# Keys and values produced transposed, and first-tile scores that stream 128 columns instead of 256

### What is the reference?

```python
# H, KV, HD = 32, 8, 128: 32 query heads share 8 key/value heads
q = (h @ wq.T).reshape(b, s, H, HD).transpose(0, 2, 1, 3)
k = (h @ wk.T).reshape(b, s, KV, HD).transpose(0, 2, 1, 3)
v = (h @ wv.T).reshape(b, s, KV, HD).transpose(0, 2, 1, 3)
q = q * cos + rotate_half(q) * sin
k = k * cos + rotate_half(k) * sin
k, v = repeat(k, 4), repeat(v, 4)
scores = q @ k.T / sqrt(HD)
scores = where(qpos >= 107, scores * key_scale[kpos], scores) + causal
out = softmax(scores) @ v        # joined over heads, then @ wo.T
```

### What does the change do?

Keys and values are computed as [dimension, token], with the weights stationary and 512 tokens streamed: 24 matmuls of 512 columns a unit for 48 of 256. The keys then take the rotary embedding with the queries' table, in three VectorE instructions and one on GpSimd, and are split from SBUF without a transpose. The values are copied by ScalarE, transposed on TensorE, and split. The second rotary table and its load are gone. The scores of query tile 0 stream 128 keys. The tables that order the work on every engine are new.

```diff
-        tab_k = sb("tab_k", [P, 2, TB, P])
+        vT = sb("vT", [P, SEQ])
...
# VectorE
-                    dve.tensor_tensor(rk_cos[:, ts, :], ps[:, :, 0:P], tab_k[:, 0, ts, :], ALU.mult)
-                    dve.tensor_tensor(rk_sin[:, ts, 0:P // 2], ps[:, :, P // 2:P],
-                                      tab_k[:, 1, ts, 0:P // 2], ALU.mult)
-                    dve.tensor_tensor(rk_sin[:, ts, P // 2:P], ps[:, :, 0:P // 2],
-                                      tab_k[:, 1, ts, P // 2:P], ALU.mult).then_inc(kv_rot, 1)
...
+                    dve.tensor_tensor(rk_cos, bank[0][:], tab_q[:, 0, :], ALU.mult)
+                    dve.tensor_tensor(rk_sin[0:half, :], bank[0][half:P, :], tab_q[half:P, 1, :], ALU.mult)
+                    dve.tensor_tensor(rk_sin[half:P, :], bank[0][0:half, :], tab_q[0:half, 1, :], ALU.mult)\
+                       .then_inc(k_rot, 1)
...
# TensorE
-                    tok = slice(SEQ * b + P * t, SEQ * b + P * t + P)
-                    r = product(bank[t // 2][:, 2 * P * (t % 2):2 * P * (t % 2) + 2 * P],
-                                [(xn_hi[:, c, tok], xn_lo[:, c, tok], wkv_hi[:, c, :], wkv_lo[:, c, :])
-                                 for c in range(CK)])
+                    cols = slice(SEQ * b, SEQ * b + SEQ)
+                    r = product(bank[t // 2][:],
+                                [(wkv_hi[:, t // 2, c, :], wkv_lo[:, t // 2, c, :], xn_hi[:, c, cols],
+                                  xn_lo[:, c, cols]) for c in (2 * (t % 2), 2 * (t % 2) + 1)],
+                                start=t % 2 == 0, stop=t % 2 == 1)
...
-                        r = pe.transpose(bank[2][:, P * t:P * t + P], rk_cos[:, t, :], ident[:])
-                    r.then_inc(kt_done, 1)
+                        r = pe.transpose(bank[2][:, P * t:P * t + P], vT[:, P * t:P * t + P], ident[:])
+                    r.then_inc(vt_done, 1)
...
-                    w = max(2, k + 1) * P
+                    w = (k + 1) * P
...
+                        if k == 0:
+                            pe.wait_ge(v_done, u + 1)
```

More of the change, by code:

```diff
@@ L52, in need, with build @@
         eng.wait_ge(sem, count)
-def build(nc, x_in, weights, bqkv, bo, rope_q, rope_k, masks, out):
+def build(nc, x_in, weights, bqkv, bo, rope, masks, out):
     with ExitStack() as ctx:
@@ L152, in build @@
         place[0] = after_inner
-        wkv_hi = sb("wkv_hi", [P, CK, 2 * P], F32R)
-        wkv_lo = sb("wkv_lo", [P, CK, 2 * P], F32R)
+        wkv_hi = sb("wkv_hi", [P, 2, CK, P], F32R)
+        wkv_lo = sb("wkv_lo", [P, 2, CK, P], F32R)
         prob1 = sb("prob1", [P, GH, 4 * P])
@@ L158, in build @@
         v_lo = sb("v_lo", [P, NB, TB, P], F32R)
-        rk_cos = xn_tmp[:, 0, :].rearrange("p (t d) -> p t d", t=TB)
-        rk_sin = xn_tmp[:, 1, :].rearrange("p (t d) -> p t d", t=TB)
+        rk_cos, rk_sin = xn_tmp[:, 0, :], xn_tmp[:, 1, :]
         assert place[0] <= top and small_end <= nc.sbuf_usable_end
@@ L197, in build @@
         f_y, f_res = sem("f_y"), sem("f_res")
-        kv_done, kv_rot, kv_rope, kt_done, kh_done, k2_scaled, k2_round, k_done, vh_done, v_done = (
-            sem(n) for n in ("kv_done", "kv_rot", "kv_rope", "kt_done", "kh_done", "k2_scaled",
+        kv_done, k_rot, k_rope, vT_done, vt_done, kh_done, k2_scaled, k2_round, k_done, vh_done, v_done = (
+            sem(n) for n in ("kv_done", "k_rot", "k_rope", "vT_done", "vt_done", "kh_done", "k2_scaled",
                              "k2_round", "k_done", "vh_done", "v_done"))
@@ L265, in ffn @@
                 if n == 0:
-                    sp.dma_start(tab_q[:], rope_q).then_inc(table_in, 16)
-                    sp.dma_start(tab_k[:], rope_k).then_inc(table_in, 16)
+                    sp.dma_start(tab_q[:], rope).then_inc(table_in, 16)
                     sp.dma_start(tab_m[:], masks).then_inc(table_in, 16)
@@ L348, in build @@
             ("gu", 0, 0), ("w", 1, 2), ("q_out", 0, 3), ("norm", 0, (0, 0)), ("s", 0, (0, 0)),
-            ("pv", -1, (2, 2)), ("s", 0, (0, 1)), ("w", 1, 3), ("t", -1, (3, 0)), ("t", -1, (3, 1)),
-            ("norm", 0, (0, 1)), ("w", 1, 4), ("kv_out", 1, 0), ("s", 0, (0, 2)), ("norm", 0, (0, 2)),
[8 rows of a table removed]
-            ("norm", 0, (3, 0)), ("s", 0, (3, 1)), ("w", 2, 0), ("norm", 0, (3, 1)), ("q_out", 1, 1),
-            ("t", 0, (2, 0)), ("norm", 0, (3, 2)), ("t", 0, (2, 1)), ("q_out", 1, 2), ("s", 0, (3, 2)),
-            ("norm", 0, (3, 3)), ("w", 2, 1), ("t", 0, (2, 2)), ("s", 0, (3, 3)),
[5 rows of a table added]
+            ("norm", 0, (1, 1)), ("norm", 0, (1, 2)), ("w", 0, 6), ("s", 0, (1, 3)), ("norm", 0, (1, 3)),
[7 rows of a table added]
         ]
         DVE_UNIT = [
[14 rows of a table removed]
[13 rows of a table added]
         ]
         PE_FIRST = [
[3 rows of a table removed]
[3 rows of a table added]
         ]
         POOL_FIRST = [
-            ("ln", 0, ("a", 2, 7)), ("q", 0, (0, 1)), ("q", 0, (1, 1)), ("q_out", 0, 0), ("kv_out", 0, 1),
-            ("q_out", 0, 1), ("q", 0, (2, 1)), ("q_out", 0, 2), ("q", 0, (3, 1)),
+            ("ln", 0, ("a", 2, 7)), ("q", 0, (0, 1)), ("q", 0, (1, 1)), ("q_out", 0, 0), ("q_out", 0, 1),
+            ("k_rot", 0, 0), ("q", 0, (2, 1)), ("q_out", 0, 2), ("q", 0, (3, 1)),
         ]
         ACT_FIRST = [
-            ("ln", 0, ("c", 2, 6)), ("kv_out", 0, 0), ("q_out", 0, 0), ("ln", 0, ("c", 2, 7)), ("kv_out", 0, 1),
-            ("q_out", 0, 1), ("kt", 0, 0), ("q_out", 0, 2),
+            ("q_out", 0, 0), ("ln", 0, ("c", 2, 6)), ("ln", 0, ("c", 2, 7)), ("q_out", 0, 1), ("k", 0, 0),
+            ("vT", 0, 0), ("v", 0, 0), ("q_out", 0, 2),
         ]
         DVE_FIRST = [
[3 rows of a table removed]
+            ("ln", 0, ("a", 2, 7)), ("q", 0, (0, 1)), ("ln", 0, ("b", 2, 7)), ("q", 0, (1, 1)), ("k_rot", 0, 0),
+            ("ln", 0, ("c", 2, 6)), ("q", 0, (2, 1)), ("ln", 0, ("c", 2, 7)), ("k", 0, 0), ("q", 0, (3, 1)),
+            ("v", 0, 0),
         ]
@@ L439, in w_parts @@
             if j < 2:
-                return tuple(w[:, 2 * j:2 * j + 2, :].rearrange("p c d -> p (c d)") for w in (wkv_hi, wkv_lo))
+                return tuple(w[:, j].rearrange("p c d -> p (c d)") for w in (wkv_hi, wkv_lo))
             if j < 6:
@@ L593, in run @@
                     split_lo(lo_b + B_PER * g + arg + 1, arg % B_RAW, *w_parts(arg))
-                elif what == "kv_out" and arg == 1:
-                    pool.wait_ge(kv_rot, 2 * u + 2)
-                    pool.tensor_tensor(rk_cos, rk_cos, rk_sin, ALU.add).then_inc(kv_rope, 1)
+                elif what == "k_rot":
+                    pool.wait_ge(k_rot, u + 1)
+                    pool.tensor_tensor(rk_cos, rk_cos, rk_sin, ALU.add).then_inc(k_rope, 1)
                 elif what == "q" and arg[1] == 1:
@@ L773, in run @@
                              w_parts(arg)[0])
-                elif what == "kv_out":
-                    half = arg
-                    act.wait_ge(kv_done, 2 * u + half + 1)
-                    if not (isinstance(u, int) and u < 2):
-                        act.wait_ge(pv_done, PAIRS * (u - 2) + TRI[3] + 2 * half + 2)
-                    act.activation(v_hi[:, b, 2 * half:2 * half + 2, :],
-                                   bank[half][:].rearrange("p (t n) -> p t n", t=2)[:, :, P:2 * P],
-                                   ACT.Copy).then_inc(vh_done, 1)
-                elif what == "kt":
-                    act.wait_ge(kt_done, u + 1)
-                    act.activation(k1_hi[:, b, 0:P], bank[2][:, 0:P], ACT.Copy)
-                    act.activation(k2_hi[:, b, P:SEQ], bank[2][:, P:SEQ], ACT.Copy).then_inc(kh_done, 1)
+                elif what == "vT":
+                    act.wait_ge(kv_done, 2 * u + 2)
+                    need(act, vt_done, u)
+                    act.activation(vT[:], bank[1][:], ACT.Copy).then_inc(vT_done, 1)
+                elif what == "v":
+                    act.wait_ge(vt_done, u + 1)
+                    if not (isinstance(u, int) and u < 2):
+                        act.wait_ge(pv_done, PAIRS * (u - 1))
+                    act.activation(v_hi[:, b].rearrange("p t d -> p (t d)"), bank[2][:], ACT.Copy)\
+                       .then_inc(vh_done, 1)
+                elif what == "k":
+                    act.wait_ge(k_rope, u + 1)
+                    act.activation(k1_hi[:, b, 0:P], rk_cos[:, 0:P], ACT.Copy)
+                    act.activation(k2_hi[:, b, P:SEQ], rk_cos[:, P:SEQ], ACT.Copy).then_inc(kh_done, 1)
                 elif what == "q_out":
@@ L1011, in run @@
                         ln_rest(n, t)
-                elif what == "kv_out":
-                    half = arg
-                    ps = bank[half][:].rearrange("p (t n) -> p t n", t=2)
-                    ts = slice(2 * half, 2 * half + 2)
-                    dve.wait_ge(vh_done, 2 * u + half + 1)
-                    if half == 0:
-                        need(dve, kt_done, u)
-                        if isinstance(u, int) and u == 0:
-                            dve.wait_ge(ln_tr, 3 * NT)
```

(57 more changed lines are left out.)

### Where does the old version spend its time?

How to read it: one execution, slowest core, us unless ns; L and a number is a source line. 1 busy time by engine, 2 the same in 40 slices (tenths; PEclk the granted TensorE clock), 3 DMA queues, 4 the chain that set the end, 5 groups by cost and what they waited for, 6 DMA issues and landing times.

```text
span 1183.3 us, 19535 instructions
## 1 busy us (share of the span) xinstructions
PE 1152.6 (97%) x6030; PEld 970.3 (82%) x6030; DVE 847.8 (72%) x2062; ACT 650.4 (55%) x1493; POOL 456.3 (39%) x378
## 2 busy tenths in 40 slices
PE   7889999989999999999999999999999999999998
PEld 6767888777888888888888888888888877788886
DVE  6668876987667676676766866767667688677655
ACT  3633442337666666665855765766666577443421
POOL 3515543554333432522622532344343150245422
PEclk8999999999999999999999999999999999999999
DMA  5102211101101100200200100110010020022101
GB/s 191 45 27 66 68 62 45 45 10 37 45 11 36 46 10 9 70 9 0 62 27 0 44 35 9 35 44 9 24 56 9 1 63 1 27 81 67 48 18 54
DMA packets 24810, 45.76 MB, mean 39 GB/s; under 512 B 2880, under 2 KB 3136, under 8 KB 24768
## 3 DMA queue, kind: packets, MB, share of 16 engines
q1 hardware_dynamic: 23904, 43.92, 12.3%
q10 hardware_dynamic: 864, 1.31, 0.3%
HBM read 43.12 MB, written 2.10 MB: 38 GB/s over the span
## 4 chain that ended last, share of the span: by engine, by line
PE 89%; DVE 7%; POOL 1%; issue 1%; ACT 1%; DMA 0%; POOLq 0%; DVEq 0%; ACTq 0%
PE bank L1115 18%; PE bank L1117 17%; PE bank L1116 17%; PE bank L1123 16%; PE bank L1126 8%; PE bank L1359 6%; PE bank L1273 2%; PE bank L1272 2%; DVE xn_tmp L857 1%; PE bank L1135 1%; PE bank L1335 1%; DVE stats L851 1%; DVE xn_lo L863 1%; POOL rstd L545 1%; DVE f_off L926 0%
## 5 line engine op out<-in xcount | busy, mean ns | idle before, releaser
L602 POOL TENSOR_TENSOR rq_cos<-rq_cos,rq_sin 128x512 f32<-128x512 f32 x64 | 82.6, 1291 | 377.3 <-DVE rq_sin L1051 377.3
L800 ACT ACTIVATE prob<-prob,nmax 128x128 f32<-128x128 f32 (+3 forms) x256 | 143.1, 559 | 87.3 <-DVE nmax L1072 86.6
L752 ACT ACTIVATE prob<-prob,rec 128x128 f32<-128x128 f32 (+3 forms) x256 | 140.9, 556 | 12.2 <-DVE rec L1096 12.1
L557 POOL TENSOR_TENSOR f_val<-f_val,f_sgn 128x512 f32<-128x512 f32 x59 | 76.2, 1292 | 179.5 <-DVE f_val L931 179.5
L1115 PE MATMUL bank<-xn_hi,wgu_lo 128*128 128x512 f32 x352 | 137.6, 391 | 2.0 <-DVE f_z L914 0.9
L1117 PE MATMUL bank<-xn_hi,wgu_hi 128*128 128x512 f32 x352 | 137.0, 389 | 0.0
L1116 PE MATMUL bank<-xn_lo,wgu_hi 128*128 128x512 f32 x352 | 137.0, 389 | 0.0
L1080 DVE TENSOR_TENSOR pt_lo<-bank,pt_hi 128x512 fp32r<-128x512 f32 x160 | 110.1, 689 | 17.8 <-ACT pt_hi L809 12.7
L809 ACT ACTIVATE pt_hi<-bank 128x512 fp32r<-128x512 f32 x160 | 93.1, 592 | 48.7 <-PE bank L1359 48.6
L1115 PE MATMUL bank<-xn_hi,wq_lo 128*128 128x512 f32 x256 | 102.8, 401 | 1.9 <-DVE v_lo L1028 1.9
L1072 DVE CUSTOM_DVE_ANT_0 prob<-bank,tab_m 128x256 f32<-128x256 f32 (+2 forms) x192 | 104.3, 543 | 0.0
(11 more groups left out here) (146 smaller groups left out, 3106.1 us busy)
## 6 DMA issues: line engine op xcount, KB each, us to landing
raw<-weights SPq DMA_DIRECT2D x149, 256.0 KB, 2.7
out<-x SPq DMA_DIRECT2D x7, 256.0 KB, 2.0
x<-x ACTq DMA_DIRECT2D x4, 256.0 KB, 6.0
x<-x SPq DMA_DIRECT2D x4, 256.0 KB, 6.0
tab_q<-rope_q SPq DMA_DIRECT2D x1, 512.0 KB, 3.8
tab_k<-rope_k SPq DMA_DIRECT2D x1, 512.0 KB, 4.6
tab_m<-masks SPq DMA_DIRECT2D x1, 384.0 KB, 5.1
raw<-weights ACTq DMA_DIRECT2D x1, 256.0 KB, 6.8
```

The costliest lines, as they stand in the source:

```text
L752: act.activation(prob[k % 2][:, h, 0:w], prob[k % 2][:, h, 0:w], ACT.Copy, scale=rec[:, k, h:h + 1]).then_inc(norm_done, 1)
L800: act.activation(prob[k % 2][:, h, 0:w], prob[k % 2][:, h, 0:w], ACT.Exp, bias=nmax[:, k, h:h + 1], scale=-1.0, accum_out=esum[:, k, h:h + ...
```

### What were the times without the change?

| what | us |
|---|---|
| median of three runs (1185.94 to 1186.4) | 1186.34 |
| time of the profiled execution | 1185.11 |
| its span | 1183.3 |
| TensorE (PE) busy in the span | 1152.6 (97%) |
| VectorE (DVE) busy | 847.8 (72%) |
| ScalarE (ACT) busy | 650.4 (55%) |
| GpSimd (POOL) busy | 456.3 (39%) |

### What was predicted before the run?

The prediction took TensorE's own instruction time as the bound: 1186.3 us less 3.2 for key and value products and 3 for first-tile scores gives 1180 us, range 1172 to 1204 us.

### What happened to the run time?

The kernel now needs 1.1% less time.

The kernel after takes 1173.84 us (median of four runs, 1172.67 to 1174.21), against 1186.37 us for the kernel before on the same chip: a ratio of 0.9892, 95% interval 0.9875 to 0.9909, so 12.5 us less. The profiled execution took 1173.48 us with a span of 1171.5 us.

The account below looks back on a forecast made before the run.

Parts of the forecast that it names:

- That TensorE had no waits to lose: Between 392 and 800 us TensorE, busy 407.63 of 408.00 us, bounds the stage; only how long its instructions hold it matters.
- That producers had slack, so that the new orders would cost a few waits at most: New orders may cost a few waits; the key chain skips TensorE, values are wanted only at the next unit's probability product.
- The key and value products: Keys and values: 768 matmuls of 256 columns (91.5 us) become 384 of 512 (88.3 us), saving 3.2 us.
- The scores: First-tile scores: 192 matmuls fall from 256 to 128 columns, saving about 3 us, between 10.9 and 1.3 us.
- That short streams might cost as much as 512 columns, 1205 us: First-tile scores at 0.230 us per 128-column matmul would add 21.7 us, giving 1205 us; chance of any slower result 0.30.

### Why was the prediction right or wrong?

The forecast was 1180 us, 6.3 us faster; 1173.84 us was measured, 12.5 us faster. Direction and range held, the size was half.

The main cause of the gain is that TensorE waits less, because of the new orders of work. With the new layout, the matmul sizes of the kernel before and its old orders, the kernel took 1187.66 us; with the new orders and nothing else changed it took 1179.25 us. By their profiles one unit fell from 47.81 to 47.31 us: TensorE spent 0.29 us less on the products with the values and 0.14 less on those for keys and values, the same matmuls with shorter waits. The steps add up so: layout alone 1.3 us slower than the 1186.37 of before (0.8 against the 1186.82 that the kernel before took when both were measured together), new orders -8.4, the wider key and value products -4.5 (1174.79), the narrower scores -1.0 (1173.84).

**That TensorE had no waits to lose: wrong, and the step that failed.** I read 407.63 us busy in 408.00 as an engine without waits, and allowed the new orders only to cost something. Printed durations of matmuls overlap by some 0.16 us and close gaps of that size. The idle time of the weight loads showed 10.0 us of waiting in the same 408 us, against 3.8 after the change. In the kernel before, the first key and value product started 0.45 us after its predecessor instead of 0.23, for the low parts of its weights, and the keys' transposes 0.32 us after theirs, for the rotary sum. By the distances between matmuls, with the matmul sizes the same, the two places cost 0.14 and 0.19 us a unit more than with the new layout and orders.

**That producers had slack, so that the new orders would cost a few waits at most: it held for the kernel after, and missed what the old orders cost.** On balance the new orders cost no waits, they took some away. In the kernel before VectorE is 72% busy, but it works in its given order and had little slack where TensorE needed it. With TensorE's order alone changed in the old layout the time was 1187.55 us: the low part of the probabilities came later behind the keys' split and three rotary instructions, and TensorE waited there. With one further swap on VectorE it was 1193.74 us. The keys' chain lost its pass through TensorE, as I said, and the transposes, now of the values, took 0.44 us of a unit for 0.63. But with the old orders the products with the values took 7.30 us for 7.02, and the kernel gained nothing (1187.66 us).

**The key and value products: right in mechanism, a little small.** I forecast 3.2 us from 768 matmuls of 256 columns becoming 384 of 512. With that alone taken back the kernel took 1177.65 us instead of 1173.84, 3.8 us; with the scores also at 256 columns the same step was worth 4.5.

**The scores: too large, from a compromise.** I had two prices for a 128-column matmul, 0.060 us drawn on from wider ones and 0.11 us as the transposes had it, and took 3 us between them. The second was right: they hold TensorE for about 0.11 us. The measured worth is 1.0 us in the kernel after and 1.8 us in the kernel before (ratio 0.9985, 0.9976 to 0.9995), not told apart by these runs. The Trainium skill, page "TensorE: Matmul & The Clock Gate", section "LDWEIGHTS (loading the stationary operand)", puts a weight load at its columns divided by 1.2 in ns, an estimate of 107 ns for 128 columns; the trace agrees in the pace, with 0.109 us from one transpose's start to the next one's and about 0.11 for these scores, while a single load prints as 0.19 us. That the load sets the pace fits the rows, but no run changed the load by itself.

**That short streams might cost as much as 512 columns, 1205 us: it didn't happen.** The kernel before with 128-column scores was 1.8 us faster.

What stays open: whether some order for the old layout would do as well. Two tries by hand didn't, which is no proof. Which engine's order the gain needs was not tested either. A part of the gain is at the start of the grouped attention: the third unit's first score starts 2.9 us earlier (344.85 us for 347.74), where the units' own pace explains 2 x 0.76 us. With the new layout and the old matmul sizes, the second unit's first score started at 303.1 us in the profile with the old orders and at 297.2 with the new ones, whose order for the first unit is new too. How the gain divides between the start and the later units was not isolated; nor was the clock at the start, told in the last section.

### What carries over to other kernels?

A TensorE that reads as fully busy can still be waiting: look at the distance between starts or ends and at the idle time of the weight loads, since overlapping durations hide waits of up to 0.16 us. Here, with the matmul sizes unchanged, 0.34 us less in a unit of 47.65 was worth 5.4 us in 16 units. Where engines work in order and feed each other in a ring, moving single steps can move the wait: 1187.55 us with TensorE's order changed in the old layout and 1193.74 with one step of VectorE's as well, against 1186.37. What gained 8.4 us was to replace the orders of all engines together. Halving the columns of a float32r matmul from 256 to 128 bought little: 0.112 us for 0.117.

### What did the runs show that was not expected?

In the kernel before, TensorE's granted clock fell just after it had waited 1.89 us at the start of the grouped attention. Its timeline there, and the windows view around it (columns as above):

```profile
271.17 0.34 PE L1117 MATMUL bank<-k_hi,qT_hi 128*128 128x384 f32 x1
273.39 0.47 PE L1115 MATMUL bank<-xn_hi,wq_lo 128*128 128x512 f32 x1 [1.89 <-DVE v_lo L1028]
...
274.48 0.63 PE L1116 MATMUL bank<-xn_lo,wq_hi 128*128 128x512 f32 x1
```

```profile
271.70:273.60 1.90, 0.21 (x1) 0.24 (x2) 1.87 (x6) 0.80 (x3) 1.46 (x2) 1.00 0.00 0
273.60:278.00 4.40, 4.40 (x18) 3.77 (x18) 2.17 (x11) 2.98 (x9) 1.05 (x1) 0.61 0.00 0
```

The mean of 0.61 lies between the two levels, 1.2 and 2.4 GHz: the matmul at 274.48 prints 0.63 us instead of 0.39. In the kernel after, TensorE had no such wait there and the clock was 1.00 from 271 to 278 us. It fell at this place in the profiles of all four kernels with the old layout, each time after the same wait of 1.89 us (0.61 to 0.70 from 273.6 to 278 us), and in none of the five with the new one (1.00 from 240 to 300 us). By the windows view the fall is worth about 4.40 x (1 - 0.61) = 1.7 us, an estimate, so that much of the 12.5 us may be the clock; no run isolated it. In the run with the new layout and the old orders the clock was 1.00 there too, though TensorE had waited four times between 260 and 271 us, the longest for 1.77 us, and the kernel was slow all the same; so the clock is not what the 8.4 us rest on.
